# Normalised rows, routing and scatters one turn nearer to their graph

## The edit

Three constants are lowered by one. The products of graph k, its softmax and the lag of its residual rows (LAG_X1) stay where they are. No instruction is added or removed except the last turn of the first stage.

```diff
 LAG_X1 = 2
-LAG_XFT = 4
-LAG_ROUTE = 8
-LAG_OUT = 11
+LAG_XFT = 3
+LAG_ROUTE = 7
+LAG_OUT = 10
 LEAD_STATS = 7
 LEAD_X0 = 2
 LEAD_XT = 1
```

## The program it belongs to

```python
# graph layer, on layernorm(x)
e = leaky_relu(sj[:, None, :] + si[:, :, None] + ab[0], 0.2)
alpha = A * exp(e)
transition = alpha / (sum(alpha, -1) + 1e-12)
for k in range(3):
    H = H + Xk @ Wk[k] + bk[k]
    Xk = einsum('bij,bjd->bid', transition, Xk)
x = x + relu(H)
# expert layer, on xf = layernorm(x), 16384 tokens, capacity 1228 per expert
probs = softmax(xf @ switch_w.T + switch_b)
routes, route_probs = argmax(probs), max(probs)
pos = cumsum(one_hot(routes))[token, routes] - 1
y = einsum('ecd,efd->ecf', buf, expert_w) + expert_b   # buf[routes, pos] = xf
x = x + where(pos < capacity, y[routes, pos], xf) * route_probs
```

## Baseline

| what | value |
|---|---|
| time, median of 3 runs | 874.78 us (874.36 to 876.35) |
| the profiled execution | 872.16 us, span 870.3 us |
| TensorE (PE) busy | 760.2 us, 87% |
| VectorE (DVE) busy | 584.1 us, 67% |
| ScalarE (ACT) busy | 520.5 us, 60% |
| GpSimd (POOL) busy | 569.6 us, 65% |
| mean granted TensorE clock | 0.958 |

### Profiler output for the unedited kernel

One profiled execution on the slowest core, in us unless ns is written; L12 is line 12 of the kernel. 1 busy time (PEld: TensorE's weight loads), 2 busy tenths in 40 slices (PEclk: granted clock), 3 DMA queues, 4 the chain that ended last, 5 costly groups with the idle time before them and its releaser, 6 DMA issues.

```text
span 870.3 us, 17416 instructions
## 1 busy us (share of the span) xinstructions
PE 760.2 (87%) x5068; PEld 673.6 (77%) x5068; DVE 584.1 (67%) x2610; ACT 520.5 (60%) x1730; POOL 569.6 (65%) x755
## 2 busy tenths in 40 slices
PE   2997999999999999999999999980877877777874
PEld 1786888888888888888888888870777776676774
DVE  5675778787878778778777877761454545545553
ACT  1455666666667666666666666662655545545551
POOL 6345577777777776777777777665465665566655
PEclk9999999999999999999999999995999999999998
DMA  7889342343334324323433242114653453544331
GB/s 247 356 334 391 107 124 89 122 127 115 104 116 140 104 93 140 125 96 104 125 125 99 88 131 85 50 47 158 194 160 119 133 160 117 167 132 146 112 115 67
DMA packets 93509, 121.10 MB, mean 139 GB/s; under 512 B 9594, under 2 KB 84557, under 8 KB 92134
## 3 DMA queue, kind: packets, MB, share of 16 engines
q1 hardware_dynamic: 78152, 68.61, 26.5%
q0 software_dynamic: 13824, 30.08, 9.8%
q10 hardware_dynamic: 1440, 21.30, 6.0%
HBM read 51.79 MB, written 76.12 MB: 147 GB/s over the span
## 4 chain that ended last, share of the span: by engine, by line
PE 78%; ACT 5%; DMA 5%; issue 3%; another core or an unknown queue 3%; POOL 3%; DVE 1%; SPq 1%; POOLq 0%; DVEq 0%; ACTq 0%
PE ps_z12b L896 10%; PE ps_z12a L896 10%; PE ps_z0a L896 8%; PE ps_z0b L896 7%; PE ps_xt L930 4%; PE ps_z0b L992 4%; PE ps_z0a L992 3%; PE ps_z12b L956 3%; PE ps_z12a L956 3%; DMA xin<-in_x 3%; PE ps_xt L924 3%; ACT x L571 3%; PE ps_lgb L896 2%; PE ps_lga L985 2%
## 5 line engine op out<-in xcount | busy, mean ns | idle before, releaser
L481 POOL DMA_INDIRECT out<-od,tok x160 | 156.9, 981 | 106.1 <-DVE od L863 68.3
L459 POOL DMA_INDIRECT rowbuf<-rows,idx x128 | 137.6, 1075 | 47.6 <-POOL rows L449 26.2
L430 POOL TENSOR_TENSOR rows<-ve,mhalf 128x1 f32<-128x1 f32 x128 | 71.5, 559 | 82.2 <-ACT ve L545 82.1
L862 DVE CAST tok<-rows 128x1 uint32<-128x1 f32 x160 | 24.1, 150 | 119.3 <-PE ps_z0b L1020 28.6
L571 ACT ACTIVATE x<-rows 128x256 f32<-128x256 f32 x160 | 96.4, 604 | 12.9 <-DMA rows<-rowbuf 12.9
L510 ACT CAST xth<-ps_xt 128x256 fp32r<-128x256 f32 x128 | 47.7, 373 | 92.9 <-PE ps_xt L930 92.8
L423 POOL TENSOR_SCALAR x<-xin,nm,r 128x256 f32<-128x256 f32 x128 | 83.8, 654 | 14.1 <-POOL r L419 7.7
L435 POOL TENSOR_SCALAR xf<-rows,nm 128x256 f32<-128x256 f32 x128 | 71.0, 555 | 30.7 <-POOL rows L430 29.2
L666 DVE TENSOR_TENSOR xtl<-ps_xt,xth 128x256 fp32r<-128x256 f32 x128 | 54.3, 424 | 43.6 <-ACT xft L513 35.9
L721 DVE TENSOR_TENSOR em<-e 128x128 f32<-128x128 f32 x128 | 37.9, 296 | 63.0 <-ACT e L537 58.8
L526 ACT ACTIVATE od<-rows,oc,oa 128x256 f32<-128x256 f32 x128 | 76.5, 602 | 1.4 <-DVE idx L839 1.4
(11 more groups left out here) (182 smaller groups left out, 2593.3 us busy)
## 6 DMA issues: line engine op xcount, KB each, us to landing
rowbuf<-ewl ACTq DMA_DIRECT2D x10, 2080.0 KB, 8.8
rows<-rowbuf SPq DMA_DIRECT2D x32, 650.0 KB
xin<-in_x SPq DMA_DIRECT2D x32, 512.0 KB, 4.3
out<-od SPq DMA_DIRECT2D x32, 512.0 KB, 3.3
ain<-in_adj SPq DMA_DIRECT2D x32, 256.0 KB
ewr<-in_ewT SPq DMA_DIRECT2D x16, 256.0 KB
out<-od,tok POOLq DMA_INDIRECT x160
rowbuf<-rows,idx POOLq DMA_INDIRECT x128
```

What stands on the lines that cost most here:

```text
L430: pool.tensor_tensor(rows[:, r, RSTD:RSTD + 1], ve2[:, g % 2:g % 2 + 1], mhalf[:, 0:1], ALU.pow).then_inc(s_r2, 1)
L459: pool.indirect_dma_start(out=rowbuf[0:limit], out_offset=bass.IndirectOffsetOnAxis(ap=idx[:, i:i + 1], axis=0), in_=rows[:, r, :], in_off ...
L481: pool.indirect_dma_start(out=out.rearrange("g n d -> (g n) d"), out_offset=bass.IndirectOffsetOnAxis(ap=tok[:, i % RY:i % RY + 1], axis=0 ...
```

## Timing with the edit

Run time went up by 19.5%.

| | before | after |
|---|---|---|
| time, median | 875.74 us (872.74 to 877.55) | 1046.32 us (1043.39 to 1047.77) |
| ratio | | 1.195 (95%: 1.193 to 1.197) |
| span of the profiled execution | 870.3 us | 1041.1 us |
| mean granted TensorE clock | 0.958 | 0.961 |

A forecast was written before the change was run, and what follows sets the result against it. TensorE was taken to pace the graph stage, with a new wait of 1.36 us in about 125 turns: 874.8 + 170 - 2.7 = 1042 us, a few more for clock, hence 1044 us, between 1024 and 1064 in 8 of 10 cases.

The forecast's parts named there:

- What bounds the graph stage: Graph stage: TensorE sets the pace, busy 274.07 of 275 us; what counts is whether it finds a new wait.
- Main cause: Head of each graph-stage turn: TensorE's transposes wait for rows GpSimd is just making, 1.3 to 1.4 us a turn.
- The sum: Whole kernel: 874.8 + 170 - 2.7 = 1042 us, a few us more for the clock, hence 1044 us.
- The copy's wait for the last product: ScalarE's turn: the copy of ps_z12b, ahead of the small operations, waits for the same turn's last product; no separate size.
- one turn less of tail: End of the graph stage: one turn less gives back the spacing of the last turns, 2.7 us.
- The clock: TensorE: with a quarter of each turn idle, a lower clock (0.93 in the expert stage) may add a few us.
- Routing and scatters: Graph stage: these two lags hang on nothing late; their only effect is a shorter tail.
- The other side: Graph stage: scaled-and-shifted rows reach TensorE before it needs them, leaving only the shorter tail, 872 us; faster by over 0.2%: 0.02.

## Afterwards

### Why the prediction was right

**What bounds the graph stage.** I said TensorE paces the first stage, which takes one graph a turn, and that only a new wait of TensorE could matter. That held: TensorE's busy time in a stretch of 275 us went from 274 to 214 us, and its new wait, for the rows that GpSimd scales and shifts, makes 160.8 us by the trace.

**Main cause.** The transposes of normalised rows, asked for one turn earlier, need rows that the turn just ending is still making: TensorE's products, ScalarE's two exponentials and its copy, ScalarE's two small operations, GpSimd's power, its scale-and-shift, transposes. The chain ended 1.2 us after TensorE was ready, so it became the loop that sets the turn, 5.6 us in place of 4.2. Three runs show it. With the transposes' lag alone at three the kernel took 1042.4 us. With the full change and the two small operations put ahead of the exponentials and the copy it took 945.2 us, although no work was taken out (the same move with the old lags was worth 6 us). With the power made twice it took 1185.7 us, and a turn at full clock grew by 0.53 us, about the length of one power.

ScalarE's program order is a link of that chain. I had said that the copy waits for the last product of the turn, and the traces don't show that. In the 128 turns after the change no idle time of ScalarE is recorded ahead of the copy: it starts 0.24 or 0.25 us behind the second exponential, and 0.25 us behind it in the run with the small operations moved too. The first exponential starts 0.04 us after the matmul that makes its input (L975), one ahead of the last product (L896 below). The last product's modelled end, 305.83 + 0.71 = 306.54, still lies 0.09 us ahead of the copy at 306.63, so this step was wrong about the path and cost the forecast next to nothing:

```profile
305.80 0.27 PE L975 MATMUL ps_t<-ident,svs 128*128 128x128 f32 x1
305.83 0.71 PE L896 MATMUL ps_z12a<-w12h,xtl 128*128 128x512 f32 x2
306.11 0.37 ACT L536 ACTIVATE e<-ps_t,svs 128x128 f32<-128x128 f32 x1
306.38 0.36 ACT L537 ACTIVATE e<-ps_t,svs 128x128 f32<-128x128 f32 x1
306.63 0.37 ACT L540 COPY z<-ps_z12a 128x256 f32<-128x256 f32 x1
306.98 0.21 ACT L545 ACTIVATE ve<-mv 128x1 f32<-128x1 f32 x1
```

The two small operations, whose input VectorE had ready at 305.79, come behind the exponentials and the copy. The Trainium skill, PSUM — Partial Sum Buffer, section Engine vs sequencer instructions, says of ScalarE, VectorE and GpSimd that their "queues are strict FIFO". The trace agrees: the second small operation started 0.35 us behind the start of the copy in the turn shown (306.98 and 306.63), and 0.83 us earlier in its turn once the program had it ahead.

**The sum.** I put the wait at 1.36 us a turn for 125 turns, 170 us. Read from the starts of the transposes from graph to graph, turns 17 to 125 took 5.75 us in the mean after and 4.32 us before: 1.43 us more. Three of those 108 turns ran partly at the lower clock (7.41 us in place of 5.85, as turns in the same place took); they make 3 x 1.56 / 108 = 0.04 us of it, and 1.39 us is the wait. The idle time of 1.24 us in the trace is smaller, because before the change the transposes, at 303.54, had started 0.16 us ahead of the modelled end of the matmul before them:

```profile
303.23 0.47 PE L996 MATMUL ps_z0a<-bkh,two_ones 128*128 128x256 f32 x1
```

At the last full turn TensorE was 171.0 us later than before (747.43 and 576.48).

That the total agrees so closely owes something to luck, as terms that I didn't have nearly cancel: 125 turns of 1.39 us are 174 us, the three turns at the lower clock add 5 us, and a gain takes 8 us off. The gain: before, VectorE once waited 7.14 us for the load of a group of graphs, and that turn took 12.0 us. The kernel before, VectorE's wait and then TensorE's timeline at that turn:

```profile
85.65 0.43 DVE L705 BATCH_NORM_STATS2 st<-xin 128x6 f32<-128x256 f32 x1 [7.14 <-DMA xin<-in_x]
```

```profile
80.25 0.38 PE L924 MATMUL ps_xt<-ident,xf 128*128 128x128 f32 x2
...
92.23 0.38 PE L924 MATMUL ps_xt<-ident,xf 128*128 128x128 f32 x2
```

The kernel after, the same two turns:

```profile
97.65 0.41 PE L924 MATMUL ps_xt<-ident,xf 128*128 128x128 f32 x2 [1.24 <-POOL xf L435]
...
103.25 0.41 PE L924 MATMUL ps_xt<-ident,xf 128*128 128x128 f32 x2 [1.21 <-POOL xf L435]
```

With longer turns the load has landed when it is wanted, as no such wait is recorded after the change, and 11.98 - 5.60 = 6.4 us come back in this one turn, where another turn loses 1.4.

**The steps that failed.** The copy's wait for the last product, above, is one. For the other, I took off 2.7 us for one turn less of tail, the turns that the graph stage runs on after its last graph. In sum nothing came back there. From the last full turn to the first transposes of the expert stage it was 609.29 - 576.48 = 32.8 us before and 780.45 - 747.43 = 33.0 us after. TensorE's rows are, before:

```profile
576.48 0.38 PE L924 MATMUL ps_xt<-ident,xf 128*128 128x128 f32 x2
...
580.46 0.38 PE L924 MATMUL ps_xt<-ident,xf 128*128 128x128 f32 x2
...
609.29 0.69 PE L1005 MATMUL ps_z12a<-ident,x 128*128 128x128 f32 x2 [16.96 <-ACT x L571]
```

and after:

```profile
747.43 0.41 PE L924 MATMUL ps_xt<-ident,xf 128*128 128x128 f32 x2 [1.25 <-POOL xf L435]
...
752.85 0.41 PE L924 MATMUL ps_xt<-ident,xf 128*128 128x128 f32 x2 [1.25 <-POOL xf L435]
...
780.45 0.69 PE L1005 MATMUL ps_z12a<-ident,x 128*128 128x128 f32 x2 [15.80 <-ACT x L571]
```

With the transposes' lag alone at three, and so with the old number of turns, the same stretch is 775.26 - 741.38 = 33.9 us:

```profile
741.38 0.41 PE L924 MATMUL ps_xt<-ident,xf 128*128 128x128 f32 x2 [1.26 <-POOL xf L435]
...
775.26 0.69 PE L1005 MATMUL ps_z12a<-ident,x 128*128 128x128 f32 x2 [16.94 <-ACT x L571]
```

So in these executions one turn less was worth 0.9 us and not 2.7, and the nearer transposes cost the tail 1.1 us, since its turns pay the wait too: the first grew from 3.98 to 5.42 us. I had counted the wait for full turns alone.

**The clock.** I allowed a few us for a lower clock. In the stretch of 275 us it was 0.99 in place of 1.00, and the three turns at the lower clock, some 5 us, are the size of that allowance. With the power made twice the clock was 0.90, and the same allowance would have been far too small for its 76 us.

**Routing and scatters.** I gave them no cost. The whole change measured a ratio of 1.193 to 1.197, the transposes alone 1.184 to 1.189, each against its own runs of the kernel before. What the other two lags add is under 1.5% and no gain. In the profiled executions the last full turn starts 6.05 us later with the whole change (747.43) than with the transposes alone (741.38); the three turns at the lower clock, which only the whole change has, make 4.7 us of it. Why they fall there was not settled.

**The other side.** I said that only rows that reach TensorE earlier would leave the time near 872 us. With the full change and the small operations moved ahead the rows came earlier, and the time fell to 945.2 us; it stopped where the chain still ended 0.55 us behind TensorE.

### What to carry to other kernels

A lag in a software pipeline is a wait that has been paid for with buffers: before shortening it, follow the value back through every engine's program order to the last thing of the same turn that it hangs on, and compare when it lands with when it is wanted. An idle engine in that chain is no slack, as one more power of 0.53 us on it lengthened every turn, and a turn taken off the tail, worth 0.9 us here, is little beside a wait in each of 128 turns. Where the lag has to be short, moving two small operations ahead of two exponentials and a copy was worth 101 us here.

### What the runs showed of the hardware

```profile
337.48 0.48 PE L924 MATMUL ps_xt<-ident,xf 128*128 128x128 f32 x2 [1.57 <-POOL xf L435]
...
338.04 1.20 PE L896 MATMUL ps_z12a<-w12h,xth 128*128 128x512 f32 x2
```

The wait alone doesn't settle it: eight turns of this execution start behind a wait of 1.57 to 1.59 us, and five of them kept the full clock. So one more operation of about 0.53 us cost 139 us in about 125 turns, 1.1 us a turn: about half of it the wait, half of it the clock.
